# Three of fourteen gathers per lap fetch 127, 126 and 124 rows in place of 128

## The chip, the cores and the metric

The kernel runs on one core of a Trainium2 chip. The metric is device microseconds; before the change the median of three runs is 914.13 us (913.38 to 914.54).

## The reference

A layer norm with a ReLU, then two relational graph convolutions over 50,000 edges sorted by destination, 3,125 nodes, 128 features and 4 relations:

```python
h = jnp.maximum(_layernorm(x, axis=-1), 0.0)
ew = (edge_weight - edge_weight.min()) / (edge_weight.max() - edge_weight.min() + 1e-08)

def _rgcn_conv(x, src, dst, edge_type, edge_weight, W, root, bias):
    xj = x[src]
    m = jnp.zeros((xj.shape[0], W.shape[2]), dtype=x.dtype)
    for r in range(W.shape[0]):
        mask = (edge_type == r).astype(x.dtype)[:, None]
        m = m + mask * (xj @ W[r])
    m = m * edge_weight[:, None]
    out = jax.ops.segment_sum(m, dst, num_segments=x.shape[0])
    return out + x @ root + bias

h = jax.nn.relu(_rgcn_conv(h, src, dst, edge_type, ew, W1, root1, b1))
h = _rgcn_conv(h, src, dst, edge_type, ew, W2, root2, b2)
return x + h
```

## The kernel before

The edges are dealt to 391 tiles of 128, four tiles to a group, four groups (slots) to a lap; each layer has 24 laps and two groups more. For each tile the source rows are brought from HBM into `gathered`, a 128x96 matrix `select` holds each edge's weight in the column of its destination and relation, and TensorE multiplies the two into a window of 24 nodes, which VectorE adds to `sums`. In each lap 14 of the 16 tiles are fetched by GpSimd's indirect DMA; the other two are made by matmuls with a one-hot matrix. A slot's gathers wait until ScalarE has placed its indices, which it does once TensorE has summed the slot's group of the lap before. TensorE waits for the gathers of a slot by a semaphore that each gather raises by 16. The second layer starts once all rows of the first are stored.

Of the kernel before, what the change touches and what calls it, by code (L numbers as in the profile page):

```python
# [28 lines left out]
P = 128  # L29
N_NODES = 3125  # L30
N_EDGES = 50000
# [3 lines left out]
NODES = BLOCKS * P  # L35
GROUP = 4
TILES = -(-N_EDGES // (P * GROUP)) * GROUP
FULL_TILES = -(-N_EDGES // P)
GROUPS = TILES // GROUP
PAIR = 2  # L40
WINDOWS = TILES // PAIR
# [2 lines left out]
COLS = NODES_IN_WINDOW * R  # L44
BCOLS = P * R
SLOTS = 4
LAPS = GROUPS // SLOTS
CHUNKS = 5
PER_CHUNK = BLOCKS // CHUNKS
# [3 lines left out]
HALVES = (slice(0, 13), slice(13, BLOCKS))  # L53
PIECES = len(MATMUL_SLOTS) * len(HALVES)
PARTS = 2


def gnn_kernel(nc, x_rows, src, dst, window_base, edge_type, edge_weight,
               W1, root1, b1, W2, root2, b2, out_rows):
    fp32 = mybir.dt.float32  # L60
    bf16 = mybir.dt.bfloat16
# [2 lines left out]
    ALU = mybir.AluOpType  # L64
# [5 lines left out]
    with ctx:  # L70
        def sb(name, shape, dt=fp32):
            return ctx.enter_context(nc.sbuf_tensor(name, shape, dt))
# [4 lines left out]
        def sem(name):  # L77
            return ctx.enter_context(nc.semaphore(name))


        rows = [nc.dram_tensor(f"rows{l}", [n, F], fp32, kind="Internal").ap() for l, n in enumerate((NODES, N_NODES))]
# [15 lines left out]
        weight = sb("weight", [P, TILES])  # L97
# [3 lines left out]
        inside = sb("inside", [P, TILES])  # L101
        regular = sb("regular", [P, TILES])
        finished_below = sb("finished_below", [P, TILES])
        tail_mask = sb("tail_mask", [P, TILES - N_EDGES // P])
        extremes = sb("extremes", [P, 2])
        extremes_all = sb("extremes_all", [P, 2])
        irregular = sb("irregular", [P, 1])
# [12 lines left out]
        ones = sb("ones", [1, P])  # L120
        slot_index = sb("slot_index", [P, SLOTS, GROUP], i32)
        source_cols = sb("source_cols", [P, len(MATMUL_SLOTS)])

        source_onehot = sb("source_onehot", [P, BLOCKS, P], fp32r)
        gathered = sb("gathered", [P, SLOTS, GROUP, F])
        select = sb("select", [P, SLOTS, GROUP, COLS])
        block_sums = sb("block_sums", [P, R, P])
# [20 lines left out]
        src_loaded = sem("src_loaded")  # L148
        edges_loaded = sem("edges_loaded")
        weights_loaded = sem("weights_loaded")  # L150
        params_loaded = sem("params_loaded")
        eps_ready = sem("eps_ready")
        constants_ready = sem("constants_ready")
        identity_ready = sem("identity_ready")
# [34 lines left out]
        gathers_begun = sem("gathers_begun")  # L189
        rows_gathered = [[sem(f"rows_gathered{l}_{s}") for s in range(SLOTS)] for l in range(2)]  # L190
        last_gathered = [[sem(f"last_gathered{l}_{k}") for k in range(GROUP)] for l in range(2)]
# [31 lines left out]
        NODE_UNIT = N_NODES  # L223
        assert NODE_UNIT * N_NODES <= 1 << 24 and PER == 2
        LAST_TILES = FULL_TILES - (GROUPS - 1) * GROUP
        TAIL = N_EDGES // P
        CLEAR_BY_POOL = NODES * R // 4
        CLEAR_BY_ACT = NODES * R * 5 // 8
        LAST_NODES = N_NODES - LAST * P
# [5 lines left out]
        def is_static(n):  # L235
            return isinstance(n, int)
# [18 lines left out]
        @block.sync  # L255
        def _(sp):
            for c in range(CHUNKS):
                sp.dma_start(x_sb[:, chunk_cols(c)].rearrange("p (b f) -> p b f", f=F), chunk_of(x_rows, c)
                             ).then_inc(x_loaded[c], 16)
            sp.dma_start(dst_sb[:, :], dst).then_inc(edges_loaded, 16)  # L260
            sp.dma_start(base_sb[:, :], window_base.partition_broadcast(P)).then_inc(edges_loaded, 16)
            sp.dma_start(type_sb[:, :], edge_type).then_inc(edges_loaded, 16)
            sp.dma_start(src_sb[:, :], src).then_inc(src_loaded, 16)
            for c in range(CHUNKS):

                sp.wait_ge(rows_by_act, c + 1)
                sp.wait_ge(rows_by_pool, c + 1)
                sp.dma_start(chunk_of(rows[0], c), h_rows[0][:, chunk_cols(c)].rearrange("p (b f) -> p b f", f=F)
                             ).then_inc(rows_stored, 16)

            def store(l, fin):
                made, goes = (h_rows[1], rows[1]) if l == 0 else (out_sb, out_rows)
                with sp.Fori(0, LAST) as b:

                    sp.wait_ge(fin["staged"], b + 1)
                    sp.dma_start(goes[ds(b * P, P), :], made[:, ds(b * F, F)]).then_inc(fin["stored"], 16)
                sp.wait_ge(fin["staged"], BLOCKS)
                sp.dma_start(goes[LAST * P:N_NODES, :], made[0:LAST_NODES, LAST * F:]).then_inc(fin["stored"], 16)
                sp.wait_ge(fin["stored"], 16 * BLOCKS)

            for l in range(2):
                store(l, regular_finish[l])
                with if_irregular(sp):
                    store(l, again_finish[l])

        @block.gpsimd
        def _(pool):
# [4 lines left out]
            first, last = 2 * GROUP, TILES - GROUP  # L292
            even = (last - first) // (SLOTS * GROUP)
            nc.gpsimd.memset(finished_below[:, 0:first], 0.0).then_inc(constants_ready, 1)
            nc.gpsimd.iota(finished_below[:, first:first + even * SLOTS * GROUP],
                           pattern=[[P, even], [0, SLOTS * GROUP]], base=0, channel_multiplier=0,
# [5 lines left out]
                           allow_small_or_imprecise_dtypes=True).then_inc(constants_ready, 1)  # L302
            nc.gpsimd.memset(ones[:, :], 1.0).then_inc(identity_ready, 1)
            nc.gpsimd.memset(identity[:, :], 0.0).then_inc(identity_ready, 1)
            nc.gpsimd.memset(tail_mask[:, :], 1.0).then_inc(identity_ready, 1)
            pool.wait_ge(identity_ready, 3)
            nc.gpsimd.affine_select(out=identity[:, :], in_=identity[:, :], compare_op=ALU.not_equal, fill=1.0,
                                    base=0, pattern=[[-1, P]], channel_multiplier=1).then_inc(identity_ready, 1)
            nc.gpsimd.affine_select(out=tail_mask[:, :], in_=tail_mask[:, :], compare_op=ALU.is_ge, fill=0.0,
                                    base=N_EDGES - 1 - TAIL * P, pattern=[[-P, TILES - TAIL]],  # L310
                                    channel_multiplier=-1).then_inc(constants_ready, 1)
            nc.gpsimd.memset(sums[:, 0:CLEAR_BY_POOL], 0.0).then_inc(sums_cleared, 1)
            for c in range(CHUNKS):

# [11 lines left out]
            nc.gpsimd.partition_all_reduce(extremes_all[:, :], extremes[:, :], P,  # L326
                                           bass.bass_isa.ReduceOp.max).then_inc(extremes_reduced, 1)

            def gather_tile(l, s, k, done):
                nc.gpsimd.indirect_dma_start(  # L330
                    out=gathered[:, s, k, :], out_offset=None, in_=rows[l],
                    in_offset=bass.IndirectOffsetOnAxis(ap=slot_index[:, s, k:k + 1], axis=0)).then_inc(done, 16)

            def gather(l, g, s, lap):


                pool.wait_ge(slot_indexed[l], g + 1)
                pool.sem_inc(gathers_begun, 1)
                for k in range(GROUP - by_matmul(l, lap, s)):
                    gather_tile(l, s, k, rows_gathered[l][s])  # L340

            for l in range(2):

# [22 lines left out]
                with if_irregular(pool):  # L366
                    with pool.Fori(0, FULL_TILES) as t:

                        pool.wait_ge(edge_indexed, t + l * FULL_TILES + 1)
                        pool.sem_inc(gathers_begun, 1)  # L370
                        nc.gpsimd.indirect_dma_start(
                            out=gathered[:, 0, 0, :], out_offset=None, in_=rows[l],
                            in_offset=bass.IndirectOffsetOnAxis(ap=edge_index[:, :], axis=0),
# [3 lines left out]
        def _(act):  # L377
# [101 lines left out]
            for l in range(2):  # L479
# [43 lines left out]
                with if_irregular(act):  # L523
                    fin = again_finish[l]
                    with act.Fori(0, BLOCKS) as b:
                        take_rows(l, fin, b)
                        take_cols(l, fin, b)
                        take_sums(l, fin, b, (edge_added, (l + 1) * FULL_TILES * BLOCKS))
                        new_block(l, fin, b)

        @block.vector
        def _(dve):
            steps = [0]

            def link(instruction):

                steps[0] += 1
                instruction.then_inc(dve_step, 1)
                dve.wait_ge(dve_step, steps[0])
# [24 lines left out]
            def edge_weights():  # L564

                dve.wait_ge(extremes_reduced, 1)
                link(nc.vector.tensor_scalar(ew_range[:, 0:1], extremes_all[:, 0:1], extremes_all[:, 1:2], 1e-8,
                                             ALU.add, ALU.add))
                link(nc.vector.reciprocal(ew_range[:, 1:2], ew_range[:, 0:1]))
                link(nc.vector.tensor_scalar(weight[:, :], ew_sb[:, :], extremes_all[:, 1:2], ew_range[:, 1:2],  # L570
                                             ALU.add, ALU.mult))
                dve.wait_ge(constants_ready, 7)
                link(nc.vector.tensor_tensor(weight[:, TAIL:], weight[:, TAIL:], tail_mask[:, :], ALU.mult))
                nc.vector.tensor_scalar(minus_weight[:, :], weight[:, :], -1.0, None, ALU.mult  # L574
                                        ).then_inc(weights_ready, 1)

# [91 lines left out]
            def every_edge(l):  # L668
                nc.vector.memset(sums[:, :], 0.0).then_inc(sums_wiped, 1)
                dve.wait_ge(sums_wiped, l + 1)  # L670
                with dve.Fori(0, FULL_TILES) as t:
                    done = (t + l * FULL_TILES) * BLOCKS
                    nc.vector.tensor_copy(edge_index[:, :], src_sb[:, ds(t, 1)]).then_inc(edge_indexed, 1)
# [326 lines left out]
```

## Time and profile before

| what | before |
|---|---|
| median of runs | 914.13 us |
| the profiled execution's own time | 915.94 us |
| its span | 914.2 us |
| GpSimd (POOL) busy | 667.8 us, 73% |
| TensorE (PE) busy | 685.2 us, 75% |
| VectorE (DVE) busy | 600.5 us, 66% |
| ScalarE (ACT) busy | 423.4 us, 46% |
| first and last gather issued at | 29.7 and 902.8 us |
| a gather's DMA from issue to landing, median | 2.5 us |
| chain that ended last | POOL 42%, issue 29%, PE 17%, DMA 9% |

The span runs from the first instruction's start to the last one's end. "issue" in the chain is time in which an engine waited for nothing that the profile shows. The work of an indirect DMA on GpSimd and the transfer that it starts are two things: the first is POOL's busy time, the second ends at the landing.

### The profile page before, as it was taken

Reading aid. Unit: us, or ns where it says so; the run is one execution under the profiler, and the core shown is the slowest. Engines: PE = TensorE matmul, PEld = TensorE weight load, DVE = VectorE, ACT = ScalarE, POOL = GpSimd, SP = SyncE. Lnnn points to the kernel's source line nnn. Section 1 sums busy time; section 2 is a strip of 40 time slices with the busy share of each in tenths; the row PEclk is TensorE's granted clock in tenths of the full one; section 3 lists DMA queues with packets and bytes.
Section 4 is the critical chain, followed back from the end, with each engine's and each line's share of the span. In section 5 each row is a group of like instructions: output and inputs, shape, how many; then the busy total and the mean of one; then the engine's idle time right before and its main releaser. Section 6 shows DMA issues by size and latency. Waiting matters only on the chain.

```text
span 914.2 us, 18886 instructions
## 1 busy us (share of the span) xinstructions
PE 685.2 (75%) x4698; PEld 635.1 (69%) x4698; DVE 600.5 (66%) x1193; ACT 423.4 (46%) x1262; POOL 667.8 (73%) x723
## 2 busy tenths in 40 slices
PE   0157878877787877878766787788777878778777
PEld 0147767777776777877756777777777877778776
DVE  5437776677767777667536666766777666776671
ACT  5434554455445545545443444544444444444450
POOL 5577777777777777777747777777777777777774
PEclk9999998999989989999969998989999899899896
DMA  6212221222212211122111212122112122211221
GB/s 183 64 52 56 57 58 55 57 55 57 57 55 55 60 55 55 55 60 55 55 37 52 58 55 57 55 57 57 55 56 59 55 55 57 58 55 55 57 58 39
DMA packets 36976, 53.48 MB, mean 58 GB/s; under 512 B 12117, under 2 KB 25665, under 8 KB 36961
## 3 DMA queue, kind: packets, MB, share of 16 engines
q0 software_dynamic: 22080, 45.26, 18.0%
q1 hardware_dynamic: 14156, 7.18, 2.8%
q10 hardware_dynamic: 724, 0.86, 0.4%
q8 instruction: 6, 0.10, 0.0%
q14 instruction: 10, 0.07, 0.0%
HBM read 48.42 MB, written 4.84 MB: 58 GB/s over the span
## 4 chain that ended last, share of the span: by engine, by line
POOL 42%; issue 29%; PE 17%; DMA 9%; ACT 1%; DVE 1%; POOLq 1%; ACTq 0%; DVEq 0%; SPq 0%
POOL gathered L330 40%; DMA gathered<-rows,slot_index 8%; PE window_ps L794 7%; PE edge_ps L822 4%; PE block_ps L877 2%; PE gather_ps L822 1%; PE block_ps L856 1%; PE block_ps L858 1%; ACT slot_index L393 1%; DMA rows<-h_rows 1%; POOL h_rows L318 1%; POOL h_rows L323 0%; PE other_block_ps L877 0%; PE turned_ps L877 0%; DVE source_onehot L640 0%
## 5 line engine op out<-in xcount | busy, mean ns | idle before, releaser
L330 POOL DMA_INDIRECT gathered<-rows,slot_index x690 | 653.4, 947 | 220.5 <-issue 209.5
L794 PE MATMUL window_ps<-select,gathered 128*128 128x96 f32 x1564 | 242.7, 305 | 201.9 <-DMA gathered<-rows,slot_index 198.1
L794 PEld LDWEIGHTS window_ps<-select,gathered 128*128 128x128 f32 x1564 | 215.9, 214 | 229.4 <-issue 138.5
L640 DVE TENSOR_TENSOR source_onehot<-other_block_ps,node_id 128x1664 fp32r<-128x1664 f32 (+1 forms) x184 | 334.5, 1819 | 0.6 <-PE other_block_ps L837 0.6
L621 DVE TENSOR_TENSOR sums<-sums,window_ps 128x96 f32 x392 | 99.6, 254 | 265.2 <-PE window_ps L794 218.9
L393 ACT COPY slot_index<-src_sb 128x4 int32 (+1 forms) x196 | 37.3, 193 | 346.1 <-PE window_ps L794 343.7
L822 PE MATMUL gather_ps<-parts,source_onehot 128*128 128x256 f32 x1150 | 183.0, 316 | 2.2 <-DVE source_onehot L640 1.7
L415 ACT ACTIVATE select<-select,weight,minus_weight 128x96 f32<-128x96 f32 x390 | 161.1, 460 | 39.4 <-ACT select L408 37.1
L822 PE MATMUL edge_ps<-parts,source_onehot 128*128 128x256 f32 x1150 | 177.9, 311 | 2.0 <-DVE source_onehot L640 2.0
L822 PEld LDWEIGHTS gather_ps<-parts,source_onehot 128*128 128x128 f32 x1150 | 165.5, 218 | 3.6 <-DVE source_onehot L640 3.5
L822 PEld LDWEIGHTS edge_ps<-parts,source_onehot 128*128 128x128 f32 x1150 | 161.5, 213 | 2.2 <-DVE source_onehot L640 2.2
L408 ACT ACTIVATE select<-numbers,key 128x96 f32<-128x96 f32 x390 | 125.1, 368 | 8.6 <-DVE minus_weight L574 8.6
L604 DVE TENSOR_SCALAR select<-constants_ps,key,weight 128x96 f32<-128x96 f32 x392 | 127.8, 369 | 0.0
L430 ACT COPY block_sums<-sums 128x512 f32 (+1 forms) x48 | 52.8, 1100 | 23.2 <-DVE sums L621 23.2
L877 PE MATMUL block_ps<-W_sb,block_sums 128*128 128x128 f32 x368 | 51.2, 285 | 0.0
L877 PEld LDWEIGHTS block_ps<-W_sb,block_sums 128*128 128x128 f32 x368 | 47.3, 201 | 0.0
L837 PE MATMUL other_block_ps<-identity,source_cols 128*128 128x128 f32 x184 | 30.3, 288 | 4.3 <-DVE source_onehot L640 2.3
L651 DVE TENSOR_REDUCE gathered<-gather_ps 128x128 f32<-128x256 f32 x46 | 19.5, 424 | 17.0 <-ACT sums L443 14.6
L837 PEld LDWEIGHTS other_block_ps<-identity,source_cols 128*128 128x128 f32 x184 | 24.9, 195 | 4.9 <-DVE source_onehot L640 2.7
L456 ACT ACTIVATE h_rows<-block_ps 128x128 f32 (+1 forms) x23 | 6.4, 278 | 46.4 <-PE block_ps L877 46.4
L852 PE MATMUL turned_ps<-identity,block_rows 128*128 128x128 f32 x46 | 16.0, 348 | 14.6 <-ACT block_rows L427 14.6
L856 PE MATMUL block_ps<-b_sb,ones 1*128 1x128 f32 x92 | 24.0, 343 | 0.0
(83 smaller groups left out, 231.0 us busy)
## 6 DMA issues: line engine op xcount, KB each, us to landing
gathered<-rows,slot_index POOLq DMA_INDIRECT x690, 2.5
x_sb<-x_rows SPq DMA_DIRECT2D x5, 320.0 KB, 5.4
rows<-h_rows SPq DMA_DIRECT2D x5, 320.0 KB, 2.8
rows<-h_rows SPq DMA_DIRECT2D x24, 64.0 KB
out_rows<-h_rows SPq DMA_DIRECT2D x24, 64.0 KB
W_sb<-W ACTq DMA_DIRECT2D x2, 256.0 KB
ew_sb<-edge_weight ACTq DMA_DIRECT2D x1, 196.0 KB, 3.2
dst_sb<-dst SPq DMA_DIRECT2D x1, 196.0 KB, 5.2
```

The lines of the kernel that those rows point to most:

```text
L330: nc.gpsimd.indirect_dma_start(out=gathered[:, s, k, :], out_offset=None, in_=rows[l], in_offset=bass.IndirectOffsetOnAxis(ap=slot_index[: ...
L393: nc.scalar.copy(slot_index[:, s, :], src_sb[:, ds(g * GROUP, GROUP)]).then_inc(slot_indexed[l], 1)
L408: last = nc.scalar.activation(select[:, s, k, :], numbers[:, 0:COLS], ACT.Abs, bias=key[:, ds(g * GROUP + k, 1)], scale=-1.0)
L415: last = nc.scalar.activation(select[:, s, k, :], select[:, s, k, :], ACT.Relu, bias=weight[:, ds(g * GROUP + k, 1)], scale=minus_weight[: ...
L430: nc.scalar.copy(block_sums[:, :, :], sums[:, ds(b * BCOLS, BCOLS)].rearrange("p (n r) -> p r n", r=R)).then_inc(fin["sums_taken"], 1)
L604: last = nc.vector.tensor_scalar(select[:, s, k, :], window_numbers, key[:, ds(t, 1)], weight[:, ds(t, 1)], ALU.is_equal, ALU.mult)
L621: nc.vector.tensor_tensor(sums[:, ds(cols[j], COLS)], sums[:, ds(cols[j], COLS)], window_ps[s % 2][:, j * COLS:(j + 1) * COLS], ALU.add).t ...
L640: nc.vector.tensor_tensor(source_onehot[:, blocks, :], sources_ps[:, None, k * P:(k + 1) * P].to_broadcast([P, count, P]), node_id[:, bloc ...
L794: return nc.tensor.matmul(window_ps[s % 2][:, j * COLS:(j + 1) * COLS], gathered[:, s, k, :], select[:, s, k, :], start=(k % PAIR == 0), s ...
L822: last = nc.tensor.matmul(gather_ps[q // len(HALVES)][:, 0:PARTS * F], source_onehot[:, b, :], parts[l][:, b, :, :].rearrange("p q f -> p ...
L837: last = nc.tensor.matmul(sources_ps[:, k * P:(k + 1) * P], source_cols[:, k:k + 1].to_broadcast([P, P]), identity[:, :], start=True, stop ...
L877: last = nc.tensor.matmul(product[:, 0:F], block_sums[:, r, :], W_sb[l][:, r * F:(r + 1) * F], start=False, stop=(r == R - 1))
```

## The change

Three places of a lap's schedule, two tiles of slot 0 and one of slot 2, hold 127, 126 and 124 edges. The edges are dealt to the tiles on the host by these counts, the last group of a layer gets a fourth tile, the unused places are filled with a copy of the tile's last edge, and a new input `real_edge` multiplies their weights by zero. `gathered` is cleared once at the start, as the short gathers leave the last partitions unwritten.

```diff
-FULL_TILES = -(-N_EDGES // P)
+FULL_TILES = TILES
+SHORT_ROWS = {(0, 0): 127, (0, 1): 126, (2, 0): 124}
+TILE_EDGES = [SHORT_ROWS.get((t // GROUP % SLOTS, t % GROUP), P) if t < LAPS * SLOTS * GROUP else P for t in range(TILES)]
...
+            sp.dma_start(real_sb[:, :], real_edge).then_inc(real_loaded, 16)
...
-            nc.gpsimd.memset(tail_mask[:, :], 1.0).then_inc(identity_ready, 1)
+            nc.gpsimd.memset(gathered[:, :, :, :], 0.0).then_inc(identity_ready, 1)
             pool.wait_ge(identity_ready, 3)
...
-            nc.gpsimd.affine_select(out=tail_mask[:, :], in_=tail_mask[:, :], compare_op=ALU.is_ge, fill=0.0,
-                                    base=N_EDGES - 1 - TAIL * P, pattern=[[-P, TILES - TAIL]],
-                                    channel_multiplier=-1).then_inc(constants_ready, 1)
...
-            def gather_tile(l, s, k, done):
+            def gather_tile(l, s, k, done, count=P):
                 nc.gpsimd.indirect_dma_start(
-                    out=gathered[:, s, k, :], out_offset=None, in_=rows[l],
-                    in_offset=bass.IndirectOffsetOnAxis(ap=slot_index[:, s, k:k + 1], axis=0)).then_inc(done, 16)
+                    out=gathered[0:count, s, k, :], out_offset=None, in_=rows[l],
+                    in_offset=bass.IndirectOffsetOnAxis(ap=slot_index[0:count, s, k:k + 1], axis=0)).then_inc(done, 16)
...
+            def lap_is_whole(lap):
+                return not is_static(lap) or lap < LAPS
...
-                    gather_tile(l, s, k, rows_gathered[l][s])
+                    gather_tile(l, s, k, rows_gathered[l][s], SHORT_ROWS.get((s, k), P) if lap_is_whole(lap) else P)
...
-                link(nc.vector.tensor_tensor(weight[:, TAIL:], weight[:, TAIL:], tail_mask[:, :], ALU.mult))
+                dve.wait_ge(real_loaded, 16)
+                link(nc.vector.tensor_tensor(weight[:, :], weight[:, :], real_sb[:, :], ALU.mult))
```

## Rows read from the trace of the kernel before

**Rows 1.** Costliest groups of the page: instruction, count, busy us, mean ns, idle before.

```profile
L330 POOL DMA_INDIRECT gathered<-rows,slot_index x690 | 653.4, 947 | 220.5 <-issue 209.5
L794 PE MATMUL window_ps<-select,gathered 128*128 128x96 f32 x1564 | 242.7, 305 | 201.9 <-DMA gathered<-rows,slot_index 198.1
```

**Rows 2.** Timeline of POOL, 0 to 40 us: start, us, instruction, idle before.

```profile
11.30 2.77 POOL L312 MEMSET sums<- 128x3200 f32 x1
...
22.61 0.53 POOL L323 TENSOR_SCALAR h_rows<-h_rows 128x128 f32<-128x128 f32 x1
29.12 0.37 POOL L326 PARTITION_ALL_REDUCE extremes_all<-extremes  x1 [5.98 <-issue]
29.70 1.30 POOL L330 DMA_INDIRECT gathered<-rows,slot_index  x1 [0.20 <-issue]
31.29 0.95 POOL L330 DMA_INDIRECT gathered<-rows,slot_index  x1 [0.30 <-issue]
```

**Rows 3.** DMA queue of the gathers, page part 3: packets, MB, share of 16 engines' span.

```profile
q0 software_dynamic: 22080, 45.26, 18.0%
```

More of the change, by code:

```diff
@@ L55, with gnn_kernel @@
 PARTS = 2
-def gnn_kernel(nc, x_rows, src, dst, window_base, edge_type, edge_weight,
+TILE_EDGES = [SHORT_ROWS.get((t // GROUP % SLOTS, t % GROUP), P) if t < LAPS * SLOTS * GROUP else P for t in range(TILES)]
+def gnn_kernel(nc, x_rows, src, dst, window_base, edge_type, edge_weight, real_edge,
                W1, root1, b1, W2, root2, b2, out_rows):
@@ L103, in gnn_kernel @@
         finished_below = sb("finished_below", [P, TILES])
-        tail_mask = sb("tail_mask", [P, TILES - N_EDGES // P])
+        real_sb = sb("real_sb", [P, TILES])
         extremes = sb("extremes", [P, 2])
@@ L150, in gnn_kernel @@
         weights_loaded = sem("weights_loaded")
+        real_loaded = sem("real_loaded")
         params_loaded = sem("params_loaded")
@@ L225, in gnn_kernel @@
         LAST_TILES = FULL_TILES - (GROUPS - 1) * GROUP
-        TAIL = N_EDGES // P
         CLEAR_BY_POOL = NODES * R // 4
@@ L571, in edge_weights @@
                                              ALU.add, ALU.mult))
-                dve.wait_ge(constants_ready, 7)
-                link(nc.vector.tensor_tensor(weight[:, TAIL:], weight[:, TAIL:], tail_mask[:, :], ALU.mult))
+                dve.wait_ge(constants_ready, 6)
+                dve.wait_ge(real_loaded, 16)
+                link(nc.vector.tensor_tensor(weight[:, :], weight[:, :], real_sb[:, :], ALU.mult))
                 nc.vector.tensor_scalar(minus_weight[:, :], weight[:, :], -1.0, None, ALU.mult
@@ L970, in by_tile, with real_edges @@
     def by_tile(a):
-        return np.ascontiguousarray(np.pad(np.asarray(a), (0, TILES * P - N_EDGES), mode="edge").reshape(TILES, P).T)
+        first = [sum(TILE_EDGES[:t]) for t in range(TILES)]
+        padded = np.pad(np.asarray(a), (0, P * TILES - N_EDGES), mode="edge")
+        columns = [np.pad(padded[f:f + n], (0, P - n), mode="edge") for f, n in zip(first, TILE_EDGES)]
+        return np.ascontiguousarray(np.stack(columns, axis=1))
+    def real_edges():
+        edges_before = [sum(TILE_EDGES[:t]) for t in range(TILES)]
+        columns = [[1.0 if p < n and f + p < N_EDGES else 0.0 for p in range(P)] for f, n in zip(edges_before, TILE_EDGES)]
+        return np.ascontiguousarray(np.asarray(columns, np.float32).T)
     def relations_side_by_side(w):
@@ L985 @@
         "edge_weight": by_tile(edge_weight),
+        "real_edge": real_edges(),
         "W1": relations_side_by_side(L0_gnn_W1),
```

## The prediction
> GpSimd's gathers bound the kernel from 29.7 us on. Each of 690 takes 947 ns and the next follows 0.30 us later [rows 1, 2], so 1.25 us apiece make about 863 us; TensorE has slack, as it waits 198 us for their data [rows 1]. Time taken off a gather in the laps therefore shortens the kernel nearly in full, 48 times over.
>
> Added on that path: two gathers, one at each layer's end, 2.5 us. The clearing of `gathered`, 2,048 elements per partition, costs about 1.8 us by the clearing of `sums` (3,200 in 2.77 us [rows 2]), and if the 6 us before the reduction follow GpSimd's own last work, the first gather moves by as much. Together 4.3 us.
>
> Removed: seven rows per lap. If all 947 ns were spent by the row (7.4 ns each), that would be 52 ns per lap, 2.5 us in 48 laps; the sum is then 916 us, and with no gain by the row 918.4.
>
> What decides is whether GpSimd's work depends on how evenly the rows spread over the DMA engines, and no row shows another size. [...]
>
> The landing should hide: 18.0% of 16 engines' 914.2 us over 88,320 rows is 30 ns a row [rows 3], so 127 rows on one engine last 3.8 us, no longer than the three gathers behind it in slot 0 take to issue.
>
> The strongest way to the other side is that uneven gathers cost more to issue, 0.1 us each, 14 us in all, plus 4.3: 932 us.
>
> Predicted 905 us, range 893 to 921; faster 0.50, within 0.2% 0.14, slower 0.36.

## The result and the profile after

The changed kernel takes 1018.26 us (median of 4 runs, 1017.84 to 1019.27) against 913.94 us before: the ratio is 1.1146, 95% interval 1.1132 to 1.116. It is slower by 104.3 us.

The page after, part 5 (busy us, mean ns, idle before), the lines that answer to [rows 1]:

```profile
L330 POOL DMA_INDIRECT gathered<-rows,slot_index x692 | 753.7, 1089 | 221.9 <-issue 217.9
L798 PE MATMUL window_ps<-select,gathered 128*128 128x96 f32 x1568 | 268.1, 326 | 282.4 <-DMA gathered<-rows,slot_index 281.2
```

GpSimd's gathers are busy 100.3 us longer (753.7 against 653.4) for two gathers more. The span grew by 101.8 us, from 914.2 to 1016.0. TensorE's wait for gathered rows grew from 198 to 281 us; the gap between two of GpSimd's gathers did not grow (below), so TensorE waits and does not hold GpSimd up. A mean of 1,089 ns hides what happened; the timeline of GpSimd over one lap (start, us, instruction, idle before) tells it:

```profile
408.13 2.56 POOL L330 DMA_INDIRECT gathered<-rows,slot_index  x1 [0.30 <-issue]
411.00 0.99 POOL L330 DMA_INDIRECT gathered<-rows,slot_index  x1 [0.30 <-issue]
412.29 0.97 POOL L330 DMA_INDIRECT gathered<-rows,slot_index  x1 [0.30 <-issue]
413.57 0.95 POOL L330 DMA_INDIRECT gathered<-rows,slot_index  x1 [0.31 <-issue]
...
418.58 1.30 POOL L330 DMA_INDIRECT gathered<-rows,slot_index  x1 [0.30 <-issue]
420.18 0.95 POOL L330 DMA_INDIRECT gathered<-rows,slot_index  x1 [0.30 <-issue]
...
427.68 2.63 POOL L330 DMA_INDIRECT gathered<-rows,slot_index  x1 [0.30 <-issue]
```

A gather's place in the lap tells its size. The first of the lap is the gather of 127 rows: 2.56 us in place of 0.95. The next, of 126 rows, takes 0.99, and the eighth, of 124 rows, 1.30. All three take longer to issue than 128 rows. The gap behind each is still 0.30 us, so nothing hides the added time. From one 127-row gather to the next there are 19.55 us here; fourteen full gathers at 1.25 us are 17.5.

The page after, part 3 (packets, MB, share of 16 engines' span), answers to [rows 3]:

```profile
q0 software_dynamic: 36736, 45.66, 18.2%
```

Before, 22,080 packets for 690 gathers were 32 each. With 32 for each of the 548 full gathers, the 144 short ones (three in each of 48 laps) have 133 each on average: nearly the same bytes go in many more packets. The share of the DMA engines hardly moves (18.0 to 18.2%), so the engines are not what fills up.

Is GpSimd kept busy by a transfer that has not drained? The DMA view of the stretch 408 to 412 us, 0.1 us to a slice, shows when data move:

```profile
DMA  0000099100000000000000000000000000181110
GB/s 0 0 0 0 0 328 287 41 0 0 0 0 0 0 0 0 0 0 0 0 0 0 0 0 0 0 0 0 0 0 0 0 0 0 4 47 5 6 4 2
```

The burst at 408.5 us belongs to the full gather issued at 406.88, whose busy time ended before. The gather of 127 rows is busy from 408.13 to 410.69, and nothing moves between 408.8 and 411.4. Its rows move from 0.7 us after that end, as those of the full gather did (busy until 407.82, moving at 408.5). The time is spent ahead of the transfer.

The start of the program after, in GpSimd's timeline:

```profile
10.19 1.79 POOL L308 MEMSET gathered<- 128x2048 f32 x1
...
29.88 0.37 POOL L326 PARTITION_ALL_REDUCE extremes_all<-extremes  x1 [5.96 <-issue]
30.49 2.90 POOL L330 DMA_INDIRECT gathered<-rows,slot_index  x1 [0.24 <-issue]
```

Clearing `gathered` takes 1.79 us, but the first gather starts at 30.49 against 29.70 in [rows 2], 0.8 us later. The 6 us of idle time before the reduction kept their length in this trace, as the prediction had supposed.

### The profile page after: what moved, and what is told of

Same layout as the page of the kernel before. It is cut to its first block, busy times and chain, and to the rows that moved or that the text cites. A ratio compares the mean times of both kernels' runs of the same rounds, so it can differ in the third digit from the quotient of the medians.

```text
span 1016.0 us, 18899 instructions
## 1 busy us (share of the span) xinstructions
PE 719.1 (71%) x4702; PEld 674.5 (66%) x4702; DVE 602.9 (59%) x1193; ACT 423.7 (42%) x1266; POOL 769.4 (76%) x724
## 3 DMA queue, kind: packets, MB, share of 16 engines
q0 software_dynamic: 36736, 45.66, 18.2%
## 4 chain that ended last, share of the span: by engine, by line
POOL 48%; issue 36%; PE 8%; DMA 5%; ACT 1%; POOLq 1%; DVE 0%; ACTq 0%; DVEq 0%; SPq 0%
POOL gathered L330 47%; DMA gathered<-rows,slot_index 4%; PE window_ps L798 3%; PE edge_ps L826 1%; PE gather_ps L826 1%; PE block_ps L881 1%; DMA rows<-h_rows 0%; POOL h_rows L318 0%; POOLq L356 0%; POOL h_rows L323 0%; PE block_ps L862 0%; PE turned_ps L881 0%; PE block_ps L860 0%; PE other_block_ps L881 0%; ACT slot_index L396 0%
## 5 line engine op out<-in xcount | busy, mean ns | idle before, releaser
L330 POOL DMA_INDIRECT gathered<-rows,slot_index x692 | 753.7, 1089 | 221.9 <-issue 217.9
L798 PE MATMUL window_ps<-select,gathered 128*128 128x96 f32 x1568 | 268.1, 326 | 282.4 <-DMA gathered<-rows,slot_index 281.2
L798 PEld LDWEIGHTS window_ps<-select,gathered 128*128 128x128 f32 x1568 | 241.1, 235 | 309.0 <-DMA gathered<-rows,slot_index 159.1
L826 PE MATMUL gather_ps<-parts,source_onehot 128*128 128x256 f32 x1150 | 210.5, 349 | 0.0
L826 PEld LDWEIGHTS gather_ps<-parts,source_onehot 128*128 128x128 f32 x1150 | 192.4, 251 | 0.3
L826 PE MATMUL edge_ps<-parts,source_onehot 128*128 128x256 f32 x1150 | 165.1, 296 | 4.2 <-DVE source_onehot L644 4.2
L826 PEld LDWEIGHTS edge_ps<-parts,source_onehot 128*128 128x128 f32 x1150 | 148.4, 196 | 6.0 <-DVE source_onehot L644 5.7
L862 PE MATMUL block_ps<-root_sb,block_cols 128*128 128x128 f32 x92 | 23.7, 341 | 0.0
```

What stands on the lines that cost most here:

```text
L330: nc.gpsimd.indirect_dma_start(out=gathered[0:count, s, k, :], out_offset=None, in_=rows[l], in_offset=bass.IndirectOffsetOnAxis(ap=slot_i ...
L798: return nc.tensor.matmul(window_ps[s % 2][:, j * COLS:(j + 1) * COLS], gathered[:, s, k, :], select[:, s, k, :], start=(k % PAIR == 0), s ...
L826: last = nc.tensor.matmul(gather_ps[q // len(HALVES)][:, 0:PARTS * F], source_onehot[:, b, :], parts[l][:, b, :, :].rearrange("p q f -> p ...
```

## The experiments

**All gathers back to 128 rows.** The new dealing of the edges, the mask, the clearing and the fourth tile of each last group stay.

```diff
-                    gather_tile(l, s, k, rows_gathered[l][s], SHORT_ROWS.get((s, k), P) if lap_is_whole(lap) else P)
+                    gather_tile(l, s, k, rows_gathered[l][s], P)
```

> The change with all gathers fetching 128 rows again; the dealing of the edges, the mask, the clearing of gathered and the fourth tile of each last group stay, so the result is still complete. Theory A (the cost is what GpSimd spends on issuing the three short gathers: 2.56, 0.99 and 1.30 us in place of 0.95): all lap time comes back, and two gathers at 1.25 us and the later start of 0.8 us stay: 917.5 us. Rival B (the other dealing of the edges, the mask and the cleared buffer carry a part of the 104 us): well above 920 us.

Measured: 919.15 us beside 915.61 us for the kernel before on the same chip, ratio 1.0037 (1.0026 to 1.0049), so 3.5 us more. The page's line of the gathers:

```profile
L330 POOL DMA_INDIRECT gathered<-rows,slot_index x692 | 655.4, 947 | 221.0 <-issue 212.1
```

The mean is 947 ns again, as in [rows 1]. Theory A holds and rival B falls. The 3.5 us (2.4 to 4.5 by the interval) are about what two gathers at 1.25 us and a later start cost (the first gather starts at 30.75 us here, 1.05 later than before): 3.55 together. The start differs from trace to trace, so it says this only roughly: with the same clearing the first gather started at 30.49 us in the changed kernel's trace and at 30.75, 31.71 and 30.64 in those of the three experiments.

**Only the gather of 127 rows back to 128.** Those of 126 and 124 rows stay.

```diff
+GATHER_ROWS = {(0, 1): 126, (2, 0): 124}
...
-                    gather_tile(l, s, k, rows_gathered[l][s], SHORT_ROWS.get((s, k), P) if lap_is_whole(lap) else P)
+                    gather_tile(l, s, k, rows_gathered[l][s], GATHER_ROWS.get((s, k), P) if lap_is_whole(lap) else P)
```

> The change with the gather of 127 rows fetching 128 again, those of 126 and 124 as in the change. Theory A: 48 laps times the 1.61 us that the 127-row gather took above a full one, and some 0.05 us more that the gathers right behind it took, are given back: 79 us, so 939 us. If the loss were shared by every gather that is not a multiple of 16 rows (rival C), two thirds of it would stay: about 985 us.

Measured: 940.68 us, ratio 1.0269 (1.0251 to 1.0286). Against the change's 1.1146 that is 0.0877 of 914 us, 80 us, given back by one gather of fourteen; theory A said 79. Rival C's share falls. The timeline of its GpSimd (start, us, instruction, idle before):

```profile
415.76 0.98 POOL L331 DMA_INDIRECT gathered<-rows,slot_index  x1 [0.30 <-issue]
417.04 0.98 POOL L331 DMA_INDIRECT gathered<-rows,slot_index  x1 [0.30 <-issue]
418.32 0.94 POOL L331 DMA_INDIRECT gathered<-rows,slot_index  x1 [0.30 <-issue]
...
423.32 1.30 POOL L331 DMA_INDIRECT gathered<-rows,slot_index  x1 [0.30 <-issue]
424.92 0.96 POOL L331 DMA_INDIRECT gathered<-rows,slot_index  x1 [0.30 <-issue]
```

The 126 and 124 rows' gathers cost 0.98 and 1.30 as in the change. What they leave over the kernel with all at 128 is 0.0232 of 914 us, 21 us, 0.44 us per lap: 0.35 of it the 124 rows' gather, the rest the 126 rows' and a few hundredths on the gathers behind them. GpSimd's busy time says the same: its gathers take 676.4 us here and 655.4 with all at 128 rows.

**Eleven sizes in one lap.** The call is edited as in the run before, with another list of counts; in place of the rows that are not fetched the sums take whatever the buffer held, so the whole time (1067.45 us, one run) is of no use; the single gathers are.

```diff
+GATHER_ROWS = {(0, 0): 113, (0, 1): 96, (0, 2): 61, (1, 0): 120, (1, 2): 112,
+               (2, 0): 125, (2, 1): 64, (2, 2): 122, (3, 0): 63, (3, 1): 32, (3, 2): 16}
```

> The change with other row counts in eleven of the fourteen gathers of a lap: 113, 96, 61, 128; 120, 128, 112; 125, 64, 122, 128; 63, 32, 16. The missing rows are not fetched, so their edges are summed with what the buffer held. What is read is how long GpSimd is busy with each. Theory A (the time is set by the rows of one DMA engine, the rows being spread over the largest number of engines up to 16 that divides their count; 0.836 us and 13.6 ns for each row of an engine, by 0.945 at 8 and 2.56 at 127): 113 rows on 1 engine 2.37 us, 96 on 16 0.92, 61 on 1 1.66, 120 on 15 0.945, 112 on 16 0.93, 125 on 5 1.18, 64 on 16 0.89, 122 on 2 engines of 61 also 1.66, 63 on 9 0.93, 32 and 16 on 16 0.86 and 0.85. Rival C (any count that is no multiple of 16 takes a slower way whose time goes by the rows): 120, 122, 125 and 63 well above 1 us, and 122 twice the 61. Rival D (time by the rows alone, the 127-row gather being slow for its place as first of the lap): 113 about 2.3 us, all others below 0.95.

The timeline of GpSimd over one lap, in the order 113, 96, 61, 128; 120, 128, 112; 125, 64, 122, 128; 63, 32, 16 rows:

```profile
408.02 2.37 POOL L332 DMA_INDIRECT gathered<-rows,slot_index  x1 [0.30 <-ACT slot_index L398]
410.69 0.92 POOL L332 DMA_INDIRECT gathered<-rows,slot_index  x1 [0.30 <-issue]
411.92 1.67 POOL L332 DMA_INDIRECT gathered<-rows,slot_index  x1 [0.31 <-issue]
413.90 0.95 POOL L332 DMA_INDIRECT gathered<-rows,slot_index  x1 [0.30 <-issue]
415.16 0.99 POOL L332 DMA_INDIRECT gathered<-rows,slot_index  x1 [0.30 <-issue]
416.45 0.97 POOL L332 DMA_INDIRECT gathered<-rows,slot_index  x1 [0.30 <-issue]
417.73 0.94 POOL L332 DMA_INDIRECT gathered<-rows,slot_index  x1 [0.30 <-issue]
418.98 1.21 POOL L332 DMA_INDIRECT gathered<-rows,slot_index  x1 [0.30 <-issue]
420.49 0.93 POOL L332 DMA_INDIRECT gathered<-rows,slot_index  x1 [0.30 <-issue]
421.72 1.68 POOL L332 DMA_INDIRECT gathered<-rows,slot_index  x1 [0.30 <-issue]
423.70 0.95 POOL L332 DMA_INDIRECT gathered<-rows,slot_index  x1 [0.30 <-issue]
424.95 0.96 POOL L332 DMA_INDIRECT gathered<-rows,slot_index  x1 [0.30 <-issue]
426.22 0.89 POOL L332 DMA_INDIRECT gathered<-rows,slot_index  x1 [0.30 <-issue]
427.41 0.86 POOL L332 DMA_INDIRECT gathered<-rows,slot_index  x1 [0.30 <-issue]
```

| rows | engines x rows of one | theory A, us | measured, us |
|---|---|---|---|
| 113 | 1 x 113 | 2.37 | 2.37 |
| 122 | 2 x 61 | 1.66 | 1.68 |
| 61 | 1 x 61 | 1.66 | 1.67 |
| 125 | 5 x 25 | 1.18 | 1.21 |
| 120 | 15 x 8 | 0.945 | 0.99 |
| 63 | 9 x 7 | 0.93 | 0.96 |
| 112 | 16 x 7 | 0.93 | 0.94 |
| 96 | 16 x 6 | 0.92 | 0.92 |
| 64 | 16 x 4 | 0.89 | 0.93 |
| 32 | 16 x 2 | 0.86 | 0.89 |
| 16 | 16 x 1 | 0.85 | 0.86 |

Theory A's line was drawn through the changed kernel's gathers of 128 and 127 rows alone; the eleven sizes are forecasts by it. The pair 61 and 122 decides: twice the rows, the same time, and by the theory both have 61 rows on one engine. Rival C had the 122 at twice the 61, and rival D had it below 0.95; both fall. Theory A misses by 0.03 to 0.045 us at 120, 125 and 63 rows (15, 5 and 9 engines by the theory) and at the gathers right behind the last two (64 and 32 rows), and by no more than 0.02 elsewhere. For the change's other two sizes the line gives 0.96 (126 rows, 9 on each of 14 engines by the theory) and 1.26 (124, 31 on each of 4), where 0.98 and 1.30 were measured.

The DMA views of single gathers show into how many shares the rows go. A full gather (418.1 to 418.8 us of this run) has 16 packets of 2 to 8 KB, 0.07 MB in all, so eight rows of 512 bytes in each. The first four lines are that gather and those of 120 rows (416.85 to 417.6 us), 125 (420.8 to 421.75) and 63 (426.62 to 427.2); the last is the 126-row gather of the run before, at 35.0 to 35.75 us:

```profile
DMA packets 32, 0.07 MB, mean 94 GB/s; under 512 B 16, under 2 KB 16, under 8 KB 32
DMA packets 30, 0.06 MB, mean 82 GB/s; under 512 B 15, under 2 KB 15, under 8 KB 30
DMA packets 80, 0.07 MB, mean 69 GB/s; under 512 B 60, under 2 KB 65, under 8 KB 80
DMA packets 18, 0.03 MB, mean 56 GB/s; under 512 B 9, under 2 KB 9, under 8 KB 18
DMA packets 48, 0.06 MB, mean 86 GB/s; under 512 B 20, under 2 KB 34, under 8 KB 48
```

The 120 rows are 15 packets of eight rows, the 63 rows nine of seven. The 125 rows are 15 large packets and five from 512 bytes to 2 KB, which five shares of 25 rows give (three packets of eight rows and one of one row each); the 126 rows are 14 large and 14 small, which 14 shares of nine give. The number of shares is the one theory A takes as engines. A gather of 113 rows, one share by the theory, shows its packets one at a time, about 0.17 us apart, where the 16 of the full gather all start within 0.3 us. This is the stretch 413.3 to 414.3 us, 0.025 us to a slice:

```profile
DMA  0004000004000000400000040000040000004000
GB/s 0 0 0 164 0 0 0 0 0 164 0 0 0 0 0 0 164 0 0 0 0 0 0 164 0 0 0 0 0 164 0 0 0 0 0 0 165 0 3 3
```

The queue's packets (page part 3 again) bear out how the rows are spread. The lines are those of the kernel with all gathers at 128 rows, with the 127-row gather alone put back, and with the eleven sizes:

```profile
q0 software_dynamic: 22144, 45.40, 19.5%
q0 software_dynamic: 25216, 45.32, 19.1%
q0 software_dynamic: 45952, 34.23, 14.5%
```

The first is 32 for each of 692 gathers. By the second the 126 and 124 rows' gathers have 128 together, and by the changed kernel's 36,736 a 127-row gather has 272. One count, found after the runs, gives all these numbers: 16 packets for every eight rows, begun or full, on the fullest engine of theory A, and 16 more. That is 32 for 128 rows, 48 for 126, 80 for 124, 272 for 127, and the third line comes out to the packet too (944 for the fourteen gathers of a lap in 48 laps, and 32 for each of the 20 other gathers). The packets are not what sets GpSimd's time, though: by this count 124 and 125 rows have 80 each and took 1.30 and 1.21 us, and 128 and 16 rows have 32 each and took 0.95 and 0.86.

## Why the prediction was wrong

- **What bounds the kernel was right.** GpSimd's stream of gathers was said to set the time, so that a change of one of a lap's gathers counts 48 times, once in each lap. With the three short gathers 2.0 us longer and those behind them a few hundredths, two laps took 39.16 us (399.04 to 438.20) where one took 17.55 before (400.61 to 418.16); that is 2.03 us more per lap, 97 us in 48 laps. With 3.5 us for the added work around them that is the span's 101.8 us nearly whole.
- **The added work was sized about right.** 4.3 us had been set for two more gathers and the clearing of the buffer. With all gathers at 128 rows and everything else of the change in place, the kernel took 3.5 us more than before (interval 2.4 to 4.5). The clearing took 1.79 us, as estimated. How much of it reached the first gather is open: against the one trace of the kernel before, four traces with the clearing have the first gather 0.8 to 2.0 us later.
- **The step that failed:** the 905 us are 914.1 less 13 us for cheaper issuing, plus the 4.3 us of added work. The 13 us were the author's estimate: row counts that use fewer DMA engines were taken as cheaper to issue, by a quarter of 947 ns each for 127 and 124 rows, which is 0.47 us per lap in full and was put at 0.28, in 48 laps. No run shows this term. In its place the runs show a loss of 98 us: GpSimd's gathers were busy for 753.7 us, and for 655.4 with the three at 128 rows again. The step has the wrong sign. Issuing took 2.56 us for 127 rows, 1.30 for 124, 0.99 for 126, against 0.95 for 128. No row of the profile before had another size, so the sign was a guess, and the guess carried the whole forecast.
- **The main cause, measured:** the kernel is 104 us slower mainly because GpSimd takes 2.56 us in place of 0.95 to issue the gather of 127 rows, in every lap. Its time to issue a gather follows the rows in one of the shares into which they are split, not the rows in all. A gather of 61 rows took 1.67 us and one of 122 rows 1.68, one of 113 took 2.37 and one of 112 only 0.94. With the 127-row gather alone back at 128 the kernel took 940.68 us, which gives back 80 of the 104 us; the 126 and 124 rows' gathers account for 21 us, the work around them for 3.5. The views do not name the engine of a packet, but their packets show the rows split into 16 shares for 128 rows, 15 for 120, 14 for 126, 9 for 63 and 5 for 125, each the largest number up to 16 that divides the rows. With the shares taken as engines, 122 rows and 61 rows both put 61 on one, and their times agree (1.68 and 1.67 us). So do the packet counts: 16 for every eight rows, begun or full, of the fullest engine so counted, and 16 more, give the 36,736 of the changed kernel and the 45,952 of the run with eleven sizes exactly.
- **The other side was named, its size was not.** The rival of the prediction was that uneven gathers cost 0.1 us more each, 932 us. They cost 0.67 us on average, because the one with all its rows on one engine costs 1.61. That all rows of such a gather stand in one engine's line was in the prediction, but only for the transfer; that GpSimd's own work would follow the same line was not considered.
- **The landing was hidden, as forecast.** The transfer of 127 rows on one engine was put at 3.8 us, and was to hide behind the three gathers that follow it in its slot. The gather took 5.6 us from the start of its issue to its landing, 3.0 of them after GpSimd's 2.56; a full gather lands after 2.5. The last gather of the slot is issued 5.4 us after it (408.13 and 413.57) and so lands later, and TensorE began that slot 2.8 us after this last one, where it had been 2.6 before (406.91 to 409.48). The first two lines are the 127-row gather at the second layer's start (ns; and us to landing), the last two TensorE's timeline after and before:

```profile
L330 POOL DMA_INDIRECT gathered<-rows,slot_index x1: 2569/2569/2569, 527.5 to 527.5; - x1
...
DMA to landing us min/median/max: 5.6/5.6/5.6
```

```profile
416.38 1.37 PE L798 MATMUL window_ps<-select,gathered 128*128 128x96 f32 x8 [3.83 <-DMA gathered<-rows,slot_index]
...
409.48 1.13 PE L794 MATMUL window_ps<-select,gathered 128*128 128x96 f32 x8 [0.51 <-DMA gathered<-rows,slot_index]
```

The mean granted clock of TensorE over the kernel fell from 0.91 to 0.86 of full speed while it waited more. With all gathers at 128 rows it was 0.90, and with the 127-row gather alone put back also 0.90. So it went with the loss; it is not its cause, as GpSimd's idle time before its gathers did not grow with it (221.9 us, and 221.0 with all at 128 rows).

## What to carry to other kernels

Where GpSimd's indirect DMAs set the time, keep their row count a multiple of 16, padding with real or dummy rows: one row less than 128 made a gather 2.7 times as long to issue (2.56 us against 0.95), and sixteen rows less saved 0.01 us. All six multiples of 16 that were run, from 16 to 128 rows, took 0.86 to 0.95 us. Not every other count is dear: 120 and 126 rows cost 0.03 to 0.04 us more than 128. The dear ones here have no large divisor up to 16: 127 (2.56 us), 113 (2.37), 122 (1.68) and 61 (1.67). All rows here are 512 bytes; other lengths were not tried. Before trimming rows, ask what one gather costs as a function of its rows; if the trace has only one size, the forecast should be wide on both sides, and one run with many sizes in one lap answers it.

## What the runs showed of the hardware

- A line through the sizes of GpSimd's indirect gathers: about 0.84 us fixed and 13.6 ns for each row of the fullest engine, the engines taken as the largest number up to 16 that divides the rows, which is the number of shares in the DMA views of 120, 125, 126 and 63 rows (15, 5, 14 and 9). Single sizes lie up to 0.045 us above it. From 128 rows down to 16, with 16 engines throughout by this count, issuing fell only from 0.95 to 0.86 us, so nearly all of a gather's cost is there whatever its size.
- A gather right behind certain sizes takes a few hundredths longer: a full one 0.97 to 0.98 us behind 120 and 126 rows, whose packets show 15 and 14 shares. It is not the slow ones that do this: behind 61 and 122 rows, which took 1.67 and 1.68 us, a full gather took 0.95 as elsewhere. What causes it was not tried.
- No data of a 127-row gather move while GpSimd issues it: nothing is moved between 408.8 and 411.4 us, and the 2.56 us of issuing end at 410.69.
- In the first two laps of the changed kernel the 127-row gather took 2.90 us, later 2.56 to 2.63; this was left open.
